# A chunked GRU on eight cores: candidate and state of steps 25 to 27 in two row halves, C's past x sums kept, three maxima moved

### Which function is being tuned?

```python
def step(h, inp):                       # over t, 2 sequences x 2048 steps, width 512
    x_t, prop = inp
    comb = jnp.concatenate([x_t, h], axis=-1)
    z = jax.nn.sigmoid(comb @ Wz + bz)
    r = jax.nn.sigmoid(comb @ Wr + br)
    comb2 = jnp.concatenate([x_t, r * h], axis=-1)
    h_cand = jnp.tanh(comb2 @ Wh + bh)
    h_new = (1.0 - z) * h + z * h_cand
    h_next = jnp.where(prop, jnp.tanh(h_new @ Wp + bp), h_new)   # prop: every fourth step
    return (h_next, h_new)
...
return x + ys
```

### What does the change do?

Steps 25 to 27 compute the own candidate's first two row tiles in the usual bank and the last two in a spare bank, with the first two finished ahead; tanh, taken and h_hi are done for each half, and the next step's gate R starts on the first half of h_hi. C no longer pairs steps 24 to 27: its x sums of steps 1 to 4 are kept (four copies on ScalarE) and seed steps 25 to 28, so that `fill(n, C)` is gone there and step 24's is single. The maxima of steps 25 to 27 are computed during loading, and the range flags after step 24.

```diff
-PAIRED = {R: [(15, 22)], Z: [(14, 23)], C: [(15, 22), (24, 27)]}
+PAIRED = {R: [(15, 22)], Z: [(14, 23)], C: [(15, 22)]}
...
+HALVED = range(PAST_LEN + 1, LAST)
+EARLY_PEAKS = 3
+PEAK_STEPS = [1, 2, 3, 4, PASS_FULL_FROM] + list(range(PASS_FULL_FROM + 1, HALVED[0]))
...
+        c_second_sums = spare[:, 0, 0:HALF * OWN].rearrange("p (m c) -> p m c", m=HALF)
...
-            return 0 < n <= REUSED and g != C
+            return 0 < n <= REUSED
         def reuses(n, g):
-            return n > PAST_LEN and g != C
+            return n > PAST_LEN
...
             def gate(g, dst, func, n):
+                if g == C and n in HALVED:
+                    act.wait_ge(c_half_summed, halved_to(n))
+                    nc.scalar.activation(dst[:, FIRST], own_sums[C][:, FIRST], func, scale=1.0 / SUM_SCALE).then_inc(c_half_done, 1)
+                    act.wait_ge(own_summed[C], n)
+                    nc.scalar.activation(dst[:, SECOND], c_second_sums, func, scale=1.0 / SUM_SCALE).then_inc(own_done[C], 1)
+                    return
...
+            def seed_second(n):
+                phase, first = own_at(n)
+                nc.scalar.activation(c_second_sums, x_sums[:, C, phase, SECOND, first:first + OWN], ACT.Copy).then_inc(seeded[C], 1)
             def seed(n, g):
+                if g == C and n in HALVED:
+                    act.wait_ge(c_half_done, halved_to(n) - 1) if n > HALVED[0] else None
+                    phase, first = own_at(n)
+                    nc.scalar.activation(own_sums[C][:, FIRST], x_sums[:, C, phase, FIRST, first:first + OWN], ACT.Copy).then_inc(c_half_seeded, 1)
+                    if n > HALVED[0]:
+                        seed_second(n)
+                    return
...
                         own_passed(n // PROP)
+                        if n == HALVED[0]:
+                            act.wait_ge(own_done[PR], n // PROP + 1)
+                            seed_second(n)
                         past_gate(C, past_cand, ACT.Tanh, n - 1)
...
                 past_gate(R, past_r, ACT.Sigmoid, n)
+                keep_past(n, C)
                 past_gate(Z, past_z, ACT.Sigmoid, n)
...
             def new_state(n):
                 new, made = hist[n % 2], states_before(n)
+                some = ALL
+                if n in HALVED:
+                    dve.wait_ge(c_half_done, halved_to(n))
+                    nc.vector.scalar_tensor_tensor(taken[:, FIRST], cand[:, FIRST], X_SCALE, z_gate[:, FIRST], ALU.mult, ALU.mult).then_inc(taken_half_ready, 1)
+                    dve.wait_ge(kept_ready, n)
+                    dve.wait_ge(taken_half_ready, halved_to(n))
+                    nc.vector.tensor_tensor(h_hi[:, FIRST], taken[:, FIRST], kept[:, FIRST], ALU.subtract).then_inc(h_half_ready, 1)
+                    some = SECOND
...
             split_w(C, 0)
+            peak(0)
             keep(5)
             split_w(C, 1)
+            peak(1)
             keep(7)
             split_w(R, 0)
+            peak(2)
             keep(9)
...
-                if n == LAST - 1:
+                if n == HALVED[0] - 1:
                     check_ranges()
...
+            def own_half_gate(n, g):
+                pe.wait_ge(seeded[g], n)
+                for half, ks in enumerate(HALVES):
+                    if half:
+                        pe.wait_ge(h_hi_ready, states_before(n))
+                    else:
+                        pe.wait_ge(h_half_ready, halved_to(n - 1))
+                    for m in range(KT):
+                        for k in range(*ks):
+                            for weights in (w_hi, w_lo):
+                                product(own_sums[g][:, m, :], weights[:, H_BLOCK + g, k, m * P:(m + 1) * P], h_hi[:, k, :])
+                pe.wait_ge(h_lo_ready, lows_before(n))
+                for m in range(KT):
+                    for k in range(KT):
+                        last = product(own_sums[g][:, m, :], w_hi[:, H_BLOCK + g, k, m * P:(m + 1) * P], h_lo[:, k, :])
+                last.then_inc(own_summed[g], 1)
+            def own_half_candidate(n):
+                def products(ms, parts):
+                    for m in range(*ms):
+                        for k in range(KT):
+                            for weights, v in parts:
+                                last = product(own_sums[C][:, m, :] if m < HALF else c_second_sums[:, m - HALF, :], weights[:, H_BLOCK + C, k, m * P:(m + 1) * P], v[:, k, :])
+                    return last
+                pe.wait_ge(c_half_seeded, halved_to(n))
+                pe.wait_ge(seeded[C], n)
+                pe.wait_ge(rh_hi_ready, n)
+                products(HALVES[0], [(w_hi, rh_hi), (w_lo, rh_hi)])
+                products(HALVES[1], [(w_hi, rh_hi)])
+                pe.wait_ge(rh_lo_ready, n - FULL_FROM + 1)
+                products(HALVES[0], [(w_hi, rh_lo)]).then_inc(c_half_summed, 1)
+                products(HALVES[1], [(w_lo, rh_hi), (w_hi, rh_lo)]).then_inc(own_summed[C], 1)
```

More of the change, by code:

```diff
@@ L99 @@
 SUMS_SLOT = ARRIVALS.index(("w", H_BLOCK + R))
-assert SUMS_SLOT + SLOTS >= len(ARRIVALS) and SUMS_SLOT < SLOTS
+C_SUMS_SLOT = ARRIVALS.index(("w", H_BLOCK + C)) - SLOTS
+assert SUMS_SLOT + SLOTS >= len(ARRIVALS) and SUMS_SLOT < SLOTS and C_SUMS_SLOT + 2 * SLOTS >= len(ARRIVALS) and C_SUMS_SLOT >= 0
 W_PIECES, PAST_PIECES, OWN_PIECES = 2 * W_BLOCKS, PAST_PARTS, OWN_PARTS
 PEAKS = W_PIECES + OWN_PIECES + PAST_PIECES + 1
-PEAK_STEPS = [1, 2, 3, 4, PASS_FULL_FROM] + list(range(PASS_FULL_FROM + 1, LAST))
+HALVED = range(PAST_LEN + 1, LAST)
+EARLY_PEAKS = 3
+PEAK_STEPS = [1, 2, 3, 4, PASS_FULL_FROM] + list(range(PASS_FULL_FROM + 1, HALVED[0]))
 PAST_PEAKS = [17, 18, 19, 21]
-assert len(PEAK_STEPS) == PEAKS - 1 and len(PAST_PEAKS) == PAST_PIECES
+assert len(PEAK_STEPS) + EARLY_PEAKS == PEAKS - 1 and len(PAST_PEAKS) == PAST_PIECES
 PAST_SPLIT_AT = {3: 1, 8: 2, 14: 3}
@@ L139, in gru_kernel @@
         past_sums = ring[:, SUMS_SLOT, 0:2 * REUSED * KT * PASTS].rearrange("p (g n m c) -> p g n m c", g=2, n=REUSED, m=KT)
+        past_c_sums = ring[:, C_SUMS_SLOT, BLOCK // 2:BLOCK // 2 + REUSED * KT * PASTS].rearrange("p (n m c) -> p n m c", n=REUSED, m=KT)
         x_own = sb("x_own", [P, OWN_LEN, KT, OWN_BLOCKS])
@@ L211, in gru_kernel @@
         past_summed, past_sums_kept, past_seeded = [[sem(f"{what}{g}") for g in GATES] for what in ("past_summed", "past_sums_kept", "past_seeded")]
+        c_half_seeded = sem("c_half_seeded")
+        c_half_summed, c_half_done, taken_half_ready, h_half_ready = [sem(n) for n in ("c_half_summed", "c_half_done", "taken_half_ready", "h_half_ready")]
         own_summed, own_done, past_all_summed, past_done = [
@@ L304, in keeps, with kept_past_sums @@
         def keeps(n, g):
-            return 0 < n <= REUSED and g != C
+            return 0 < n <= REUSED
         def reuses(n, g):
-            return n > PAST_LEN and g != C
+            return n > PAST_LEN
+        def kept_past_sums(n, g):
+            return past_c_sums[:, n - 1] if g == C else past_sums[:, g, n - 1]
         def pair_place(n, g):
@@ L336, in past_seed @@
             if reuses(n, g):
-                return past_gate_sums[g], past_sums[:, g, n - PAST_LEN - 1]
+                return past_gate_sums[g], kept_past_sums(n - PAST_LEN, g)
             columns = PASTS + keeps(n, g)
@@ L343, in vector_seeds, with halved_to @@
             return n < FULL_FROM and g != C or n == 0
+        def halved_to(n):
+            return n - HALVED[0] + 1
+        FIRST, SECOND = slice(0, HALF), slice(HALF, KT)
         def after_prop(n):
@@ L478, in keep_past @@
                     act.wait_ge(past_summed[g], n)
-                    act.wait_ge(w_lo_ready, lows_to(H_BLOCK + R))
-                    nc.scalar.activation(past_sums[:, g, n - 1], wide_sums[g][:, :, 1:], ACT.Copy).then_inc(past_sums_kept[g], 1)
-            def seed(n, g):
+                    act.wait_ge(w_lo_ready, lows_to(H_BLOCK + (C if g == C else R)))
+                    nc.scalar.activation(kept_past_sums(n, g), wide_sums[g][:, :, 1:], ACT.Copy).then_inc(past_sums_kept[g], 1)
+            def seed_second(n):
+                phase, first = own_at(n)
+                nc.scalar.activation(c_second_sums, x_sums[:, C, phase, SECOND, first:first + OWN], ACT.Copy).then_inc(seeded[C], 1)
+            def seed(n, g):
+                if g == C and n in HALVED:
[5 more added lines that the diff above has]
+                    return
                 phase, first = own_at(n)
@@ L593, in _ @@
                     for j, passes_done in enumerate((own_done, past_done)):
-                        act.wait_ge(passes_done[PR], n // PROP + 1)
-                        seed_pass(n // PROP + 1, j)
+                        if n not in HALVED or j:
+                            act.wait_ge(passes_done[PR], n // PROP + 1)
+                            seed_pass(n // PROP + 1, j)
+                if n == HALVED[-1]:
+                    act.wait_ge(own_done[C], done(n, C))
+                    seed_pass(QUADS - 1, 0)
```

(17 more changed lines are left out.)

### What does the profiler show before the change?

One profiled execution on the slowest core, in us unless ns is written; L12 is line 12 of the kernel. 1 busy time (PEld: TensorE's weight loads), 2 busy tenths in 40 slices (PEclk: granted clock), 3 DMA queues, 4 the chain that ended last, 5 costly groups with the idle time before them and its releaser, 6 DMA issues.

```text
span 236.7 us, 13069 instructions; the slowest of 8 cores (235.1 to 236.7 us)
## 1 busy us (share of the span) xinstructions
PE 216.9 (92%) x5852; PEld 205.2 (87%) x5852; DVE 184.5 (78%) x418; ACT 152.4 (64%) x370; POOL 32.5 (14%) x47
## 2 busy tenths in 40 slices
PE   2399899999789998999999999999999999889894
PEld 1178787899788997899899999999999999889893
DVE  1386689588788896889767886998868977888886
ACT  3376878467869868876757664675547556476641
POOL 0000000022222222243100000000013331133110
PEclk9999999999999999999999999999999999999999
DMA  5899998000000000000000000000000000200010
GB/s 111 257 351 313 337 316 289 14 3 3 3 3 6 3 7 3 4 6 3 6 3 6 4 3 6 3 6 3 6 4 4 6 3 6 93 6 3 3 73 22
DMA packets 5529, 13.57 MB, mean 57 GB/s; under 512 B 608, under 2 KB 3808, under 8 KB 4704
## 3 DMA queue, kind: packets, MB, share of 16 engines
q1 hardware_dynamic: 5184, 12.70, 16.7%
q10 hardware_dynamic: 288, 0.01, 0.1%
HBM read 11.66 MB, written 1.05 MB: 54 GB/s over the span
## 4 chain that ended last, share of the span: by engine, by line
PE 69%; DVE 9%; DMA 8%; ACT 7%; issue 4%; SPq 4%; DVEq 0%; ACTq 0%
PE own_bank L961 36%; PE past_bank L961 26%; DMA ring<-x_past_in 8%; PE spare L961 2%; ACT past_hi L499 2%; PE spare L1071 2%; PE spare L1077 2%; PE spare L1074 2%; DVE peaks L676 1%; DVE h_hi L714 1%; DVE taken L708 1%; ACT cand L443 1%; SPq L370 1%; SPq L381 1%; ACT w_store L432 1%
## 5 line engine op out<-in xcount | busy, mean ns | idle before, releaser
L961 PE MATMUL own_bank<-h_hi,w_store 128*128 128x65 f16 x1392 | 51.2, 193 | 4.4 <-DVE h_hi L745 2.4
L961 PEld LDWEIGHTS own_bank<-h_hi,w_store 128*128 128x128 f16 x1392 | 46.2, 97 | 5.9 <-issue 5.7
L961 PE MATMUL past_bank<-past_hi,w_store 128*128 128x64 f16 (+2 forms) x1008 | 46.1, 200 | 0.6 <-issue 0.6
L961 PEld LDWEIGHTS past_bank<-past_hi,w_store 128*128 128x128 f16 x1008 | 39.7, 98 | 0.8 <-issue 0.8
L486 ACT ACTIVATE own_bank<-x_sums 128x260 f32<-128x260 f32 x84 | 32.3, 391 | 4.4 <-DVE x_sums L637 2.4
L961 PE MATMUL past_bank<-past_h,w_store 128*128 128x64 f16 x912 | 34.3, 194 | 0.4
L961 PEld LDWEIGHTS past_bank<-past_h,w_store 128*128 128x128 f16 x912 | 30.3, 98 | 1.0 <-issue 0.5
L961 PE MATMUL own_bank<-rh_hi,w_store 128*128 128x65 f16 x688 | 25.4, 193 | 1.6 <-DVE rh_hi L692 1.4
L961 PEld LDWEIGHTS own_bank<-rh_hi,w_store 128*128 128x128 f16 x688 | 23.0, 97 | 2.4 <-issue 2.1
L443 ACT ACTIVATE cand<-own_bank 128x260 f32<-128x260 f32 x28 | 10.7, 384 | 18.3 <-PE own_bank L961 18.3
L708 DVE SCALAR_TENSOR_TENSOR taken<-cand,z_gate 128x260 f32<-128x260 f32 x28 | 12.0, 429 | 13.2 <-ACT cand L443 12.4
(11 more groups left out here) (100 smaller groups left out, 377.7 us busy)
## 6 DMA issues: line engine op xcount, KB each, us to landing
ring<-w_in SPq DMA_DIRECT2D x6, 1024.0 KB, 14.6
ring<-x_past_in SPq DMA_DIRECT2D x4, 780.0 KB, 10.9
ring<-w_in SPq DMA_DIRECT2D x4, 256.0 KB, 8.3
x_own<-x_own_in SPq DMA_DIRECT2D x2, 272.0 KB, 6.4
x_own<-x_own_in SPq DMA_DIRECT2D x1, 544.0 KB, 9.8
out<-y SPq DMA_DIRECT2D x1, 512.0 KB, 3.4
out<-y SPq DMA_DIRECT2D x1, 384.0 KB, 3.2
out<-y SPq DMA_DIRECT2D x1, 128.0 KB, 1.7
```

Source lines behind the costliest of these rows:

```text
L961: return nc.tensor.matmul(dst, weights, v, start=False, stop=True, skip_group_check=True)
```

### How fast was the old version?

| | us |
|---|---|
| median of 3 runs | 239.84 (239.62 to 240.36) |
| the profiled execution | 238.6 |
| its span, slowest core (all: 235.1 to 236.7) | 236.7 |
| PE busy | 216.9 (92%) |
| DVE busy | 184.5 (78%) |
| ACT busy | 152.4 (64%) |
| POOL busy | 32.5 (14%) |

### What was predicted before the run?

TensorE was taken to bound the kernel, nearly gapless from step 24 on, losing time to waits for the new state's high part. From 239.84 us, 2.1 us gained and 0.2 us charged gave 237.9 us, range 237.0 to 239.0.

### What happened to the run time?

The edit hardly moved the run time (-0.43%).

| | before | after |
|---|---|---|
| median, same chip, 17 runs each | 240.0 us | 238.85 us |
| ratio, 95% interval | | 0.9957 (0.9943 to 0.9971) |
| the profiled execution | 238.6 us | 238.73 us |
| its span, slowest core (all cores) | 236.7 (235.1 to 236.7) | 236.9 (235.1 to 236.9) |
| PE busy | 216.9 us | 217.0 us |

The change makes the kernel 1.15 us faster by the medians, 0.43% by the ratio. One of the 17 runs after (254.6 us), and one each of three kernels timed in the experiments, ran at a lower granted clock on some cores; such runs are left out of the ratios and means. The prediction was 237.9 us (2 us faster); the time lies inside its range (237.0 to 239.0), but the gain is a little over half of the forecast one, by the medians and by the ratio.

The account below looks back on a forecast made before the run.

Parts of the forecast that it names:

- Steps 25 and 27 gain 0.5 us each: After steps 25 and 27: gate R starts about 0.7 us earlier, less roughly 0.2 us new wait for h_lo; 0.5 us each.
- Step 24 gains almost nothing, as maximum and flags hold VectorE: Step 24: its shorter fill gains almost nothing, because the maximum and range flags hold VectorE until the pass arrives.
- Step 26 gains 0.7 us, with its paired fill gone: Step 26: halves let gate R start earlier and the paired x fill of C vanishes too; 0.7 us gained.
- The last steps gain 0.4 us: Last steps: the 1.21 us maximum no longer stands ahead of rh_hi and step 28's single fill goes; 0.4 us gained.
- Loading and the four copies cost 0.2 us: Loading: three maxima mostly absorbed by VectorE's idle time, C's four copies mostly by ScalarE's; 0.2 us charged for both.
- The way to slower: Loading: maxima delay each bank's emptying fully, TensorE stalls three times, 3.6 us, giving 241.3 us; chance of slower 0.04.

### Why the gain was half of what was predicted

The main cause of the measured gain (1.15 us, of which the trace shows 1.02 from step 24's candidate to the end) is the halving of candidate and state in steps 25 and 26, together with the maxima moved out of its way. Without the halves the kernel took 239.64 us against 238.85 us with them, and steps 25 to 27 were 0.76 us longer. With the halves, but the maxima and range flags late as before, it took 239.71 us; the end was 0.60 us longer, and some 0.4 us may be owed to a stall which that edit brought into loading. Neither of these two kernels was shown to be faster than the one before (ratios 0.9979 and 0.9994, both with intervals that reach 1). The rest of the 1.02 us is 0.31 in step 28 and 0.17 for the vanished fill of step 26, less 0.22 lost at step 24 and its pass.

The waits of 0.62 us for h_hi, the high part of the new state, are gone, because gate R starts on the first half right behind the two past gates. That is the mechanism that was forecast. The sizes were not; step by step, the forecast first:

- *Steps 25 and 27 gain 0.5 us each.* Step 25 gained 0.37 us, step 27 nothing (6.57 us before, 6.56 after). This is the largest miss, 0.5 us. In step 27 the second half of h_hi started 0.47 us behind its input on all cores, 0.10 us being usual, for no wait that the trace shows. The stall belongs to a place in VectorE's instruction stream: 11 small memsets ahead of it removed it there (step 27: 6.19 us, 0.37 less) and made it appear 256 instructions earlier in the stream; one memset removed it too. So 0.37 us of the miss is the stall, and the other 0.12 us is the row of VectorE operations told under step 26. Nothing in the trace of before hinted at the stall: there the instruction with the same number (rh of step 28) needs no wait and starts on time behind a running one. The Trainium skill, "Runtime: NRT & Kernel Launch", section "Instruction fetch mechanics", says that an engine's instruction memory is refilled in blocks of 256 instructions and that the crossing is mostly hidden. The trace agrees on the distance, and shows 0.47 us where it isn't hidden. That the refill is the cause is inferred from the distance and from a packet on the instruction queue that starts 0.64 to 0.69 us behind the stalled instruction on every core; no packet could be matched to the wait itself, so it isn't shown.
- *Step 24 gains almost nothing, as maximum and flags hold VectorE.* The step was seen and mis-sized: the shorter fill gave 0.43 us, and the wait behind the pass took 0.65, a loss of 0.22. Both causes had been named, but set down as if they could at most eat up what the fill gives. Moving both away brought the stretch from pass to gate R from 3.44 back to the 2.79 us of before, moving the flags alone to 3.08: the flags cost 0.36, the maximum 0.29. The maximum had cost almost nothing before, where the pass came 0.43 us later and found it just over.
- *Step 26 gains 0.7 us, with its paired fill gone.* It gained 0.55: 0.17 by the fill (6.57 us with the halves left out, against 6.74 before) and 0.38 by the halves. Gate R did start early, but VectorE makes h_lo (the state's low part, for gate R's last products) and past_rh (r times state of the past columns, for the past candidate) after both halves and the full state; they are ready 1.18 and 1.72 us after gate R starts. The limit moved to that row of VectorE operations. The 0.2 us of new wait for h_lo was forecast (it is 0.27), the further 0.13 us for past_rh was not.
- *The last steps gain 0.4 us.* They gained 0.31. The single fill that left step 28, 0.49 us long, uncovered a 0.55 us wait for past_rh, so that nothing was won by it; the gain came with the maximum and the flags ahead of rh_hi gone (with them back, step 28 took 0.51 us more).
- *Loading and the four copies cost 0.2 us.* A stall of about 0.5 us was forecast, to be swallowed by a wait further on. A stall of 0.45 to 0.99 us was seen on six of eight cores, but the wait that was to swallow it (0.62 us on the core read) stood on three of the eight cores of before alone, so most cores had nothing to set against the stall. The timed runs bound the cost to at most 0.3 us (1.02 us gained at the end, at least 0.70 in all); in two variants it is estimated at 0.35 (halves left out) and 0.43 us (eleven memsets). It isn't resolved further.
- The way to slower, three full stalls while loading, did not happen: there was one.

In sum the end was to gain 2.1 us and gained 1.02: short by 0.5 in step 27, 0.22 in step 24, 0.15 in step 26, 0.13 in step 25 and 0.09 in the last steps. That the time still fell inside the stated range (237.0 to 239.0 us) is owed to its width.

### What carries over to other kernels?

When a chain is split so that its first half comes early, look at once for what the same engine still has to do after the second half, and at which consumer needs it: here h_lo (the low part of the state) and past_rh (r times the past state) ended the gain at 0.38 us where 0.62 us of wait had been. What is put on an engine just ahead of the operation that others wait for costs what it outlasts the engine's idle time by, and that changes when another engine becomes faster: a 1.21 us maximum cost almost nothing until a shorter fill brought the pass forward, and then it and three flag instructions lengthened the pass by 0.65 us. And in a program whose engines run side by side to hundredths of a microsecond, check every repeat of a step for one that is longer than the others: the cause may be its place in the instruction stream, and an instruction more or less ahead of it moves it.

### What did the runs show of the hardware?

- VectorE stood idle for 0.46 to 0.47 us ahead of numbers 569 and 313 of its instruction stream, where the instruction at that number followed directly behind a wait for the engine's own result. With the wait itself at that number (one memset more) the gap was the usual 0.10 us. In the kernels with the pass freed and with late maxima number 313 was h_lo of step 15, behind such a wait, too; there the engine was still busy for 0.3 us of it, and the gap was 0.12 us.
- Half the columns took far more than half the time: 0.29 to 0.30 us for 130 columns beside 0.42 to 0.43 for 260 on VectorE, 0.28 beside 0.39 on ScalarE.
- past_rh took 0.61 to 0.62 us wherever the whole of it ran inside GpSimd's scaling of y (steps 21 to 27, all cores of four kernels), and 0.41 to 0.43 otherwise, as in these rows of the kernel with eleven memsets (the first from step 14, the others from step 27):

```profile
125.91 0.42 DVE L811 TENSOR_TENSOR past_rh<-past_r,past_h 128x256 f16<-128x256 f32 x1
...
224.21 1.08 POOL L441 TENSOR_SCALAR y_part<-hist 128x256 f32<-128x256 f32 x1 [4.29 <-DVE hist L771]
...
224.50 0.62 DVE L811 TENSOR_TENSOR past_rh<-past_r,past_h 128x256 f16<-128x256 f32 x1
```

h_lo and past_kept, the VectorE operations that overlap it on either side, were not longer (0.43 and 0.41 us). The 0.2 us lie on the chain that now ends the step; what they would give back was not tried.
